# Transformer layer with top-2 experts: the router of the first 512 rows moved behind their down product, in a program of eight cores

## What was changed

- GpSimd queues W1 and W2 without a break; the x rows of chunk 1 and the router's weights are no longer among them. The router's weights come behind W2. Tiles 4 and 5 of x are loaded by SyncE once the third group of W2 has landed, tiles 6 and 7 once the last group but one has.
- Chunk 0 keeps two of its x tiles in `yb`, so `res_add(0)` and `res_add(1)` need no load. Its normalized rows are not stored at the start.
- `router_h(0, ...)` runs behind the first down product; the rest of router 0 runs in up product 1. Down product 1 holds routers 1 and 2 (`ROUTE`). The later chunks hold one router, as before.
- `first_pass_x(8)` loads and normalizes the four tiles of chunk 0 again while the last chunk runs, and stores them then. The gather of the table waits for these stores, and `block_indices` stands behind them on VectorE.

```diff
-O_X1 = O_W2 + 24 * 1024
+O_X1 = O_XN + 4096
+ROUTE = {1: {(0, 0): ("h", 1), (2, 0): ("t", 1, 0), (2, 16): ("t", 1, 1), (3, 0): ("l", 1), (4, 16): ("r", 1),
+             (5, 0): ("h", 2), (6, 16): ("t", 2, 0), (7, 0): ("t", 2, 1), (7, 16): ("l", 2)}}
+for c in range(2, NCH - 1):
+    ROUTE[c] = {(0, 0): ("h", c + 1), (2, 0): ("t", c + 1, 0), (3, 0): ("t", c + 1, 1), (4, 0): ("l", c + 1),
+                (7, 0): ("r", c + 1)}
...
         def xraw(g):
             if g < 4 or g >= 8:
-                b = yb if g in (2, 3) else xin
+                b = yb if g < 2 else xin
                 return b[:, (g % 2) * D:(g % 2 + 1) * D]
-            return big[:, O_X1 + (g - 4) * 2048:O_X1 + (g - 3) * 2048].bitcast(F32)
+            if g < 6:
...
 
         def xn0(g):
             if g < 4:
                 return big[:, O_H + (24 + 2 * g) * 512:O_H + (26 + 2 * g) * 512]
-            if g < 8:
...
                             if f0 == f:
                                 t.wait_ge(d_w1[gi], 16)
-                    if c == 0 and f in (14, 16, 18, 20):
-                        turn_x(4 + (f - 14) // 2)
-                    if c == 0 and f == 24:
-                        for i in range(4):
-                            router_h(0, i)
                     if c and f == 0:
                         for i in range(2, 4):
                             xt_ready(c, i)
-                        t.wait_ge(v_he, 4 * min(c + 1, NCH))
+                        t.wait_ge(v_he, 4 * min(c + 1 if c > 1 else 1, NCH))
                         if c == 1:
                             t.wait_ge(v_y, 6)
+                    if c == 1 and f == 2:
+                        t.wait_ge(v_he, 4)
                     if n >= 3:
                         t.wait_ge(a_h, n - 2)
-                    if c == 1 and f == 12:
-                        ranks(1)
+                    if c == 1 and f == 8:
+                        turn_hg(0, 0)
+                    if c == 1 and f == 11:
+                        turn_hg(0, 1)
+                    if c == 1 and f == 13:
+                        logits(0)
+                    if c == 1 and f == 21:
+                        ranks(0)
+                    if c == 2 and f == 6:
+                        ranks(2)
                     if c == NCH - 1 and f == 26:
                         table()
                     for k in range(KD):
...
 
             def down_first():
                 for f in range(NF):
-                    if f == 3:
-                        turn_hg(0, 0)
-                    if f == 5:
-                        turn_hg(0, 1)
-                    if f == 8:
-                        logits(0)
-                    if f == 17:
-                        ranks(0)
-                    if f == 20:
-                        router_h(1, 0)
-                        router_h(1, 1)
-                    if f == 23:
-                        router_h(1, 2)
-                        router_h(1, 3)
+                    if f == 18:
+                        turn_x(4)
+                        turn_x(5)
                     for gi, (f0, _) in enumerate(W2G):
                         if f0 == f:
                             t.wait_ge(d_w2[gi], 16)
                     if f == 0:
                         t.wait_ge(a_h, NF)
-                        t.wait_ge(a_pe, 8)
-                        t.wait_ge(v_he, 4)
                     for i in range(3):
                         for h in range(2):
                             mm = down_mm(2 * i + h, i, h, f)
...
                                 mm.then_inc(s_dn, 1)
                 for hn in (6, 7):
                     if hn == 7:
-                        turn_hg(1, 0)
-                        turn_hg(1, 1)
+                        turn_x(6)
+                        turn_x(7)
                     t.wait_ge(v_y, dn_free(hn))
                     for f in range(NF):
                         mm = down_mm(hn, 3, hn - 6, f)
                     mm.then_inc(s_dn, 1)
-                logits(1)
+                for i in range(4):
+                    router_h(0, i)
 
             def down(c):
-                r = c + 1
                 for j in range(8):
-                    if r < NCH:
-                        if j == 0:
-                            for i in range(4):
-                                router_h(r, i)
-                        if j == 2:
-                            turn_hg(r, 0)
-                        if j == 3:
-                            turn_hg(r, 1)
-                        if j == 4:
-                            logits(r)
-                        if j == 7:
-                            ranks(r)
                     hn = 8 * c + j
-                    t.wait_ge(v_y, dn_free(hn))
-                    if j == 0:
-                        t.wait_ge(a_h, NF * c + 28)
+                    if (j, 0) not in ROUTE.get(c, {}):
+                        t.wait_ge(v_y, dn_free(hn))
                     for f in range(NF):
+                        step = ROUTE.get(c, {}).get((j, f))
+                        if step:
+                            if step[0] == "h":
+                                for i in range(4):
+                                    router_h(step[1], i)
+                            elif step[0] == "t":
+                                turn_hg(step[1], step[2])
+                            elif step[0] == "l":
+                                logits(step[1])
+                            else:
+                                ranks(step[1])
+                            if f == 0:
+                                t.wait_ge(v_y, dn_free(hn))
+                        if j == 0 and f == 0:
+                            t.wait_ge(a_h, NF * c + 28)
                         if j == 0 and f >= 28:
...
                     a.wait_ge(s_up, n + 1)
                     if n == 0:
                         a.wait_ge(d_c, 16)
-                    if c == 0 and f == 24:
-                        a.wait_ge(d_xs0, 80)
                     a.activation(hsl(f), UPB[n % 3][:, :], AF.Relu, bias=cst[:, C_FB1 + f:C_FB1 + f + 1]).then_inc(a_h, 1)
-                    if c == 1 and f == 4:
-                        r_exp(1)
-                    if c == 0:
-                        if f in (13, 15, 17, 19):
-                            x_evict(4 + (f - 13) // 2)
-                        if f == 8:
-                            a.dma_start(rep[:, :], dRep[:, :]).then_inc(d_rp, 16)
-                            a.dma_start(idF[:, :], dIdF[:, :]).then_inc(d_if, 16)
+                    if c == 1 and f in (6, 9):
+                        for i in range(2):
+                            r_gelu_tile(0, 2 * (f // 9) + i)
+                    if c == 1 and f in (8, 11):
+                        hg_evict_pair(0, f // 9)
+                    if c == 1 and f == 15:
+                        r_exp(0)
+                    if c == 2 and f == 1:
+                        r_exp(2)
 
...
             for c in range(NCH):
                 up(c)
                 if c == 0:
-                    r_gelu(0)
-                    hg_evict(0)
-                    r_exp(0)
+                    for i in range(4, 8):
+                        x_evict(i)
+                elif c == 1:
                     r_gelu(1)
                     hg_evict(1)
+                    r_exp(1)
+                    r_gelu(2)
+                    hg_evict(2)
                 elif c + 1 < NCH:
                     r_gelu(c + 1)
...
-                        v.wait_ge(s_hx, 2 * (g // 4))
-                    else:
-                        v.wait_ge(d_xt[g % 2], 16 * ((g - 8) // 2))
-                        v.wait_ge(d_xs[g % 2], 16 * ((g - 8) // 2))
+                if 6 <= g < 8:
+                    v.wait_ge(s_px, g - 1)
+                    v.wait_ge(d_xs[g % 2], xs_count(g - 2))
+                elif g >= 8 and i < 2:
+                    v.wait_ge(s_lg, g // 4 if g >= 12 else 1)
+                elif g >= 32:
+                    v.wait_ge(d_xs[g % 2], xs_count(g - 2))
+                    v.wait_ge(d_xs0, 16)
+                elif g >= 8:
+                    v.wait_ge(d_xt[g % 2], 16 * ((g - 8) // 2))
+                    v.wait_ge(d_xs[g % 2], xs_count(g - 2))
...
-            first_pass_x(1)
-            for i in range(4):
-                h_evict(0, i)
-            for i in range(4):
-                affine(0, i)
-            shift_logits(0)
-            top2(0)
-            slots(0)
-            for i in range(4):
-                h_evict(1, i)
+            first_pass_x(1, (0,))
             v.wait_ge(d_fb, 16)
             res_add(0)
             res_add(1)
-            affine(1, 0)
             y_evict(0)
             y_evict(1)
-            affine(1, 1)
+            first_pass_x(1, (1,))
             y_evict(2)
             y_evict(3)
-            affine(1, 2)
-            affine(1, 3)
+            h_evict(0, 0)
+            h_evict(0, 1)
             res_add(2)
             y_evict(4)
             y_evict(5)
+            h_evict(0, 2)
```

(194 more changed lines are left out.)

46 lines of the change are left out of this document (22 added, 24 removed).

## The program it belongs to

```python
def _L0_attn_ref(x, r1_w, r1_b, ln_g, ln_b, r2_w, r2_b, temp, route_bias, W1, b1, W2, b2):
    xf = x.reshape(-1, d)                                   # d = 1024
    h = xf @ r1_w + r1_b                                    # router, 512 wide
    mu = jnp.mean(h, axis=-1, keepdims=True)
    var = jnp.mean((h - mu) ** 2, axis=-1, keepdims=True)
    h = (h - mu) * jax.lax.rsqrt(var + LN_EPS) * ln_g + ln_b
    h = jax.nn.gelu(h, approximate=False)
    logits = (h @ r2_w + r2_b) / temp + route_bias          # 6 experts
    p = jax.nn.softmax(logits, axis=-1)
    top_v, top_i = jax.lax.top_k(p, TOP_K)                  # 2 of 6
    probs = jnp.zeros_like(p).at[jnp.arange(n)[:, None], top_i].set(top_v)
    hh = jnp.einsum('nd,edf->enf', xf, W1) + b1[:, None, :] # 1024 -> 1536
    even = (jnp.arange(W1.shape[0]) % 2 == 0)[:, None, None]
    act = jnp.where(even, jax.nn.gelu(hh, approximate=False), jax.nn.silu(hh))
    eo = jnp.einsum('enf,efd->end', act, W2) + b2[:, None, :]
    return jnp.einsum('ne,end->nd', probs, eo)

def _L0_ffn_ref(hidden_states, W1, b1, W2, b2):             # 1024 -> 4096 -> 1024
    h = jax.nn.relu(jnp.einsum('bsh,hi->bsi', hidden_states, W1) + b1)
    return jnp.einsum('bsi,ih->bsh', h, W2) + b2

xn = _layernorm(x, axis=-1)
x = x + _L0_attn_ref(xn, ...) + _L0_ffn_ref(xn, ...)
```

## Where the time went without the edit

| what | value |
|---|---|
| median of 3 runs | 1876.6 us (1853.41 to 2047.46) |
| profiled execution | 1841.33 us |
| its span, slowest core | 1839.1 us (the other cores 1794.9 to 1823.5) |
| mean granted TensorE clock, by core | 0.982 to 0.991 |
| PE busy | 1746.3 us, 95% of the span |
| VectorE, ScalarE, GpSimd busy | 32%, 39%, 24% |
| dense layer / experts | until about 1020 us / from there |

### Profiler output for the unedited kernel

One profiled execution on the slowest core, in us unless ns is written; L12 is line 12 of the kernel. 1 busy time (PEld: TensorE's weight loads), 2 busy tenths in 40 slices (PEclk: granted clock), 3 DMA queues, 4 the chain that ended last, 5 costly groups with the idle time before them and its releaser, 6 DMA issues.

```text
span 1839.1 us, 27743 instructions; the slowest of 8 cores (1794.9 to 1839.1 us)
## 1 busy us (share of the span) xinstructions
PE 1746.3 (95%) x10042; PEld 968.8 (53%) x10042; DVE 592.7 (32%) x1389; ACT 722.7 (39%) x1271; POOL 443.7 (24%) x450
## 2 busy tenths in 40 slices
PE   4899999999999999999999999998979999999996
PEld 2344444443444444444444666665656666666663
DVE  4145343243423433434311232232222233222332
ACT  2321411312213122132130566664646665656652
POOL 2001112011011111110120254423324443335321
PEclk9999999999999999999999999999989999999998
DMA  9994486787595777865818897698979988999763
GB/s 212 195 172 84 86 126 134 115 118 124 99 145 127 96 134 127 142 122 92 160 39 274 203 146 137 140 158 169 202 131 148 143 151 208 249 131 161 146 168 64
DMA packets 174309, 265.71 MB, mean 144 GB/s; under 512 B 121520, under 2 KB 121904, under 8 KB 170448
## 3 DMA queue, kind: packets, MB, share of 16 engines
q0 software_dynamic: 52112, 180.33, 52.0%
q1 hardware_dynamic: 121488, 82.60, 25.7%
q10 hardware_dynamic: 576, 1.02, 0.2%
HBM read 418.47 MB, written 102.24 MB: 283 GB/s over the span
## 4 chain that ended last, share of the span: by engine, by line
PE 72%; DMA 18%; issue 4%; DVE 2%; POOL 1%; another core or an unknown queue 1%; ACT 1%; DVEq 0%; POOLq 0%; ACTq 0%; SPq 0%
PE ps L386 23%; PE ps L392 18%; PE ps L478 15%; PE ps L495 14%; DMA y<-big,reps 5%; DMA y<-xin,reps 3%; DMA big<-ws,reps 3%; DMA big<-fW 3%; PE ps L313 2%; DMA y<-yb 2%; DMA yb<-x 2%; POOL r1buf L1170 0%; POOL big L1137 0%; DMA y<-yb,reps 0%
## 5 line engine op out<-in xcount | busy, mean ns | idle before, releaser
L386 PE MATMUL ps<-big 128*128 128x512 bf16 x2024 | 448.2, 384 | 20.2 <-DMA big<-fW 6.7
L392 PE MATMUL ps<-big 128*128 128x512 bf16 x2048 | 447.9, 379 | 1.1 <-ACT big L565 1.1
L495 PE MATMUL ps<-big 128*128 128x512 bf16 x1776 | 392.6, 381 | 20.8 <-DMA big<-ws,reps 19.6
L478 PE MATMUL ps<-big 128*128 128x256 bf16 x3552 | 396.4, 274 | 5.9 <-ACT big L589 4.2
L478 PEld LDWEIGHTS ps<-big 128*128 128x128 bf16 x3552 | 348.6, 98 | 55.7 <-issue 6.9
L589 ACT ACTIVATE big<-ps,bb,big 128x256 bf16<-128x256 f32 x576 | 280.5, 574 | 200.7 <-PE ps L478 186.8
L386 PEld LDWEIGHTS ps<-big 128*128 128x128 bf16 x2024 | 199.2, 99 | 264.8 <-issue 34.4
L565 ACT ACTIVATE big<-ps,csts 128x512 bf16<-128x512 f32 x256 | 174.8, 687 | 398.8 <-PE ps L386 376.3
L392 PEld LDWEIGHTS ps<-big 128*128 128x128 bf16 x2048 | 198.5, 98 | 236.4 <-issue 2.0
L495 PEld LDWEIGHTS ps<-big 128*128 128x128 bf16 x1776 | 174.2, 98 | 226.0 <-issue 26.5
L589 ACT ACTIVATE big<-ps,bb,reps 128x256 bf16<-128x256 f32 x312 | 151.1, 575 | 108.3 <-PE ps L478 107.2
(11 more groups left out here) (129 smaller groups left out, 699.9 us busy)
## 6 DMA issues: line engine op xcount, KB each, us to landing
ws<-eW POOLq DMA_DIRECT2D x96, 384.0 KB, 9.8
yb<-x SPq DMA_DIRECT2D x34, 512.0 KB, 10.1
y<-yb SPq DMA_DIRECT2D x32, 512.0 KB, 5.7
big<-fW POOLq DMA_DIRECT2D x14, 1024.0 KB, 79.0
xin<-x SPq DMA_DIRECT2D x26, 512.0 KB, 13.1
xs<-xn SPq DMA_DIRECT2D x12, 256.0 KB
xs<-hgG SPq DMA_DIRECT2D x12, 256.0 KB
big<-fW POOLq DMA_DIRECT2D x4, 512.0 KB, 44.7
```

The lines of the kernel that those rows point to most:

```text
L386: mm = t.matmul(UPB[n % 3][:, :], big[:, O_W1 + f * 1024 + k * 128:O_W1 + f * 1024 + (k + 1) * 128], big[:, xo + k * 512:xo + (k + 1) * 51 ...
L392: return t.matmul(dn_bank(hn)[:, :], big[:, O_H + f * 512 + i * 128:O_H + f * 512 + (i + 1) * 128], big[:, O_W2 + f * 1024 + h * 512:O_W2 ...
L478: mm = t.matmul(EB[q][:, j * 256:(j + 1) * 256], big[:, w + f * 1024 + k * 128:w + f * 1024 + (k + 1) * 128], big[:, x0 + k * 256:x0 + (k ...
L495: mm = t.matmul(ED[h][:, :], big[:, h0 + f * 256 + i * 128:h0 + f * 256 + (i + 1) * 128], big[:, w + f * 1024 + h * 512:w + f * 1024 + (h ...
```

## Forecast, written ahead of the run

Weight arrival bounds the first stretch, with TensorE full behind it. A front gain of 19 to 20 us, 10 after moved router work, less 3 to 4 of waits and 1 to 2 at the end, nets about 5: 1868 us, range 1842 to 1888.

## On the chip

The kernel now needs 2.0% more time.

The changed kernel takes 1.0198 times as long as the kernel before, with a 95% interval of 1.0121 to 1.0275, which is some 37 us of 1860. It is slower; whether by more or less than 2%, the interval leaves open. Its four runs took 1873.29, 1885.63, 1895.22 and 2035.55 us. In some executions of both kernels one whole die runs slower; the ratio leaves these out, the medians (1890.43 us against 1962.03 us for the kernel before, which did so in two of four runs) do not and cannot be compared. The profiled execution took 1885.63 us.

A forecast was written before the change was run, and what follows sets the result against it.

The forecast's parts named there:

- net gain of 5 us: Whole kernel: what remains of the front's gain after moved router work, waits for VectorE and the loss at the end.
- the weights' arrival bounds the front: First stretch: dense weights bound it; taking about 5 MB out ahead of W2 brings W2 in at about 125 us, not 140.
- the 6 us of waits for VectorE: Before up product 1: some 6 us of waits while VectorE normalizes tiles 6 and 7.
- some 10 us of router work: Behind up product 1's start: router 1's 6.9 us of matmuls and 3 us of transposes, logits and ranks, moved, not removed.
- the front's gain: Up product 1 begins near 157 us instead of 176.6, gaining 19 to 20 us; moved router work leaves 10 us.
- two routers in down product 1 leave VectorE little slack: Down product 1: routers 1 and 2 together cost 3 to 4 us of waits.
- renormalizing four tiles eats nearly all of it: At the end: the second normalizing uses nearly all of 26.5 us of slack; at most 1 to 2 us are lost.
- The 26.5 us between the last index and the transposed table: At the end: taken as slack, last index ready at 927 us, transposed table taken at 954 us.
- The slower side that I named: Whole kernel: about 1915 us if router 2's chain and the late table each hold TensorE 20 us or more; slower 0.05.
- router 2's chain: Slower case: router 2's chain, in down product 1, holds TensorE for 20 us or more.
- the late table: Slower case, at the end: the table comes late and holds TensorE for 20 us or more.

The follow-up runs named there:

- VectorE's order altered: Changed kernel with tiles 8 and 9 normalized before top2(0), ranks(0) four slices later, router 2's h_evict before tile 6's residual addition and y_evict(12); 1.0063 against the kernel before.

## Afterwards

### Why the prediction was wrong

It forecast 1868 us, a net gain of 5 us (which from 1876.6 us gives 1871.6), in a range of 1842 to 1888 us; the kernel became 2% slower, and the median of its four runs was 1890.43 us (1873.29 to 2035.55). The main cause of the loss is chunk 1: it took 49.6 us longer on the median core. About 30 us of this are waits of TensorE for routers 1 and 2, 6 us are matmuls at the lower clock that came with the waits, and most of the rest is router work moved there.

- That the weights' arrival bounds the front, and that taking other transfers out from between them helps, was right. The last W2 group landed at 122.4 us on core 0, where I had put 125, and TensorE's last wait for weights ended there. What follows up to up product 1 took 38.5 us, where I had put 32: the 6 us of waits for VectorE were 9.7 us (5.2 ahead of the transposes of tiles 6 and 7 and 4.5 ahead of up product 1 itself), and 1.7 us went into matmuls at the lower clock. So up product 1 began at 161.0 us instead of 176.6 us, a gain of 15.6 us, where I had put 157 us and 19 to 20.
- That some 10 us of router work are only moved behind this point was right in sum. One router's transposes, logits and ranks are not 3 us, though, but 1.3 us (a down product with them takes 56.6 us, the last one without them 55.3 us); what makes up for it is that router 0's went behind this point too. Without TensorE's gaps over 0.3 us and without the cost of the lower clock, up product 1 took 2.0 us longer and down product 1 8.6 us. So 5 us were left of the front's gain, where I had 10.
- The step that failed is "two routers in down product 1 leave VectorE little slack, which I price at 3 to 4 us of waits". TensorE waited 14 us for router 1 at the end of up product 1 and 16 us for router 2 in down product 1 (and 2.3 us for router 0's transposes). On top of this, matmuls at 1.2 GHz outside of the waits cost 3.5 us in the one and 4.0 us in the other product, against 1.6 us and nothing before (worked out from the clock records of the traces: half of the time at that level).
- Of the 14 us in up product 1 nothing stood in the sum at all. Router 1 used to be finished before up product 1. Now its first block may enter the buffer only when x tiles 10 and 11 have been loaded into it and normalized, and this chain begins with tiles 8 and 9, which VectorE took up at 200.9 us, after the exponential of router 0, although they had landed by 191 us. With VectorE taking them up before that (and router 0's ranks four slices later to match) up product 1 went from 83.4 to 69.7 us. Cutting the loads of tiles 10 and 11 short brought it to 73.4 us. Both act on one chain. On core 0 the load of tile 11 went out 11.7 us late and took 16.8 us instead of the 6.3 us that it took when it was issued earlier; that the scatter of router 0's slots beside it is the reason was not tried by itself.
- The 16 us in down product 1 I laid to VectorE. They are the product of two things: a chain with two routers in it, and DMA engines that are full with the weight casts (share 0.99 from 250 to 280 us on core 5). With the 16 casts moved away the waits fell to 2.5 us and down product 1 to 69.2 us. With VectorE's order altered it only fell to 81.7 us, and with two residual loads cut short to 83.4 us, which is no more than its scatter. In the kernel before, the same casts cost nothing there on the median core, since with one router in the product nobody waited for the stores and loads beside them: its down product 1 took 56.6 us, and three of the eight cores waited 1.3 to 3.1 us.
- The end: "renormalizing four tiles eats nearly all of it, so at most 1 to 2 us are lost". The last up product took 8.7 us longer, and with the second normalizing and its loads left out it was back at 55.5 us. Two things were read too lightly. The 26.5 us between the last index and the transposed table hold the table's gather, so the slack was 22 us. And the tiles have to be loaded first: on core 0 VectorE stood 14.05 us for the load of the third of the four. The computing of the block indices stands behind this, so the gather was issued at 979.9 us, when TensorE had waited since 972.1 us; the stores of the renormalized rows had landed by 973.6 us and did not hold it.
- The slower side that I named was 1915 us, by router 2's chain and the late table holding TensorE for 20 us or more each. They held it for 16 and 4 us on the median core. The 14 us for router 1, the clock and the smaller gain in front did the rest, and the sentence named none of the three.

One point stays open: the sum of the cures. No kernel combined the two changes of order, the moved casts and the end. The kernel with the two orders alone, complete, came to 1.0063 times the time before (0.9988 to 1.0139), which is not told apart from it. The one with the casts moved lost in up product 3, 96.8 us instead of 62.5 us, more than it won, because the transposes for router 4 stood behind the doubled casts.

### What to carry to other kernels

Work that is moved off a stretch bound by transfers is not hidden by the place where it lands: ask there which buffers its helpers need, and when those are filled. A serial chain across VectorE, ScalarE and a DMA had no slack here to share with a second one, and a landing time must be read in the stretch to which the wait moves, with the background traffic of that stretch (4.8 or 18.8 us for the same store). When one engine runs several chains in program order, put what is already there ahead of what has still to come back from another engine; here this was worth 13.7 us of 83.4 in one product, and it also brought the next load out ahead of other traffic.

### What the runs showed of the hardware

- Sixteen HBM-to-HBM casts of 384 KB in the background took a 512 KB store from 4.8 to 18.8 us and a 512 KB load from 6.3 to 17.4 us from issue to landing (core 0, the changed kernel with and without the casts in down product 1).
- What is issued beside the scatter of a router's slots (eight indirect stores of 128 rows of 8 bytes, over some 10 us) lands late, though the scatter alone leaves the DMA engines at a share of 0.01 to 0.05. In up products 2 to 6 of the changed kernel's core 0, DMA transposes took 5.4 to 18.5 us beside it and 3.1 to 4.7 us clear of it. A load of 64 bytes a row, issued as the scatter began, was not ready for VectorE until 9 us later. The reason was not tried.
- The waits of TensorE cost more than their length. Some 32 us of waits in chunk 1 came with 7.5 us that matmuls at 1.2 GHz outside of them cost, against 1.6 us in the kernel before (median core). On core 0 the granted clock of 225 to 250 us, wait included, was 0.73 with the 13.6 us wait at 225.5 us, and 0.91 in the kernel with VectorE's order altered, where a 5.9 us wait stood in that stretch.
- ScalarE stopped once in an up product on some cores, and the profile names no releaser of this core for it. On core 5 of the changed kernel (ScalarE's timeline, start us, length us, and the idle time before it):

```profile
365.61 1.84 ACT L581 ACTIVATE big<-ps,csts 128x512 bf16<-128x512 f32 x3 [8.82 <-remote]
```

  In the kernel before this happened on die 0 (6.62 us on core 0 at 324.8 us), in the changed kernel on die 1, where up products 2 to 6 took up to 70 us instead of 62 us. What sets it was not tried. It is in both kernels and moves between the dies, so it is a reason to compare medians of cores and not one core with one core.
